# Eight-stage transformer kernel on one core: own rows for each expert choice, and three stages as single programs

## The chip, the cores and the metric

The kernel runs on one core of one Trainium2 chip. The metric is the device time of one execution in microseconds, the median of the runs. Engines are named as in the profile: PE (TensorE), DVE (VectorE), ACT (ScalarE), POOL (GpSimd) and SP (SyncE, which here only issues DMAs).

## The reference

Four sequences of 1024 tokens with 128 features (4096 tokens, float32) run through eight layers, each added to its input after a layer norm:

```python
x = x + state_space_scan(layernorm(x))
x = x + ffn(layernorm(x)) # x @ int4(W) + bias + (x @ a) @ b
x = x + multi_query_attention(layernorm(x)) # 16 heads of 64, causal
x = x + ffn(layernorm(x))
x = x + single_head_attention(layernorm(x)) # one head of 128, causal
x = x + moe_layer(layernorm(x))
x = x + full_attention(layernorm(x)) # 16 heads of 8, 1024 keys, no mask
x = x + moe_layer(layernorm(x))
```

`int4(W)` is `clip(round(W / s), -8, 7) * s` with `s = max|W| / 7` over the whole matrix. `moe_layer` is a small attention across the four sequences and 8 experts:

```python
h = hidden + attention(ln(hidden)) @ proj # 4 x 4 causal, 16 heads of 8
top_p, top_i = top_k(softmax(ln(h) @ router), 2) # two choices a token
# each expert takes its first 1280 tokens; the others of it are dropped
exp_out = gelu(tokens_of_expert @ w1) @ w2 # 128 -> 512 -> 128
h = h + sum over the two choices of top_p * exp_out
```

## The kernel before, in words

The activations stay in SBUF as `X`, 128 partitions by 32 tiles (of 128 tokens) by 128 features. `program` (L2748) runs eight stages one after the other; `end_stage` closes each with a barrier of all engines, so nothing overlaps from one stage to the next. Each engine has its own instruction list and they meet by semaphores. The row statistics for the next layer norm are gathered while a stage writes X (`row_moments`, bn_stats, L154), and `stream_stats` turns them into `rstd` and `shift` at the start of a stage, in a block of its own.

**Feed-forward**, `ffn` (L197), runs twice. The weights' largest magnitude comes from a DVE maximum along each row and POOL's `partition_all_reduce` (L230); DVE then quantizes (L241 to L249) and waits for that first. Then 8 groups of 4 tiles, in a loop with two buffers: DVE norms (L194), PE transposes (L285), ACT copies them to `uT` (L311), PE multiplies ones by the bias into PSUM (L296) and adds the product with `weff` on top (L298), DVE adds that to X (L265) and gathers stats.

**Single-head attention**, `causal_single` (L1271), loops over four batches on every engine. A batch begins with norms (L1310), their transposes (L1374) and the projections Q, K and V (L1378, L1381, L1385), and has 8 query tiles (units): scores of 128 to 1024 keys (L1396), a mask added by the product of an identity and `hide` in float32 (L1399), maximum (L1319), exp (L1360), transposes of the probabilities (L1413), DVE's copy of them into one buffer `pT` (L1333), output (L1418), and the add to X (L1339). Scores are made one unit ahead, within the batch only.

**Experts**, `experts` (L1450), runs twice. The front part makes QKV with the layer norm's weight folded into the matrix and its bias into a bias that DVE and POOL add (L1805, L1669), the 4 x 4 attention (products L1532 and L1536), the projection, and the routing: logits, the two choices (L1872 to L1880), counts by expert, and the place of each choice. POOL sends each token's row by indirect DMA to its two slots of `rows_in` in DRAM (L1657). SP then stores X itself into `sums` (L1584). The expert loop reads 1280 rows of `rows_in` per expert (10 tiles), turns them, and does hidden layer (L2142), gelu and output (L2130). DVE scales the outputs by the gate into `y` (L1979), and POOL adds them to `sums` with 10 indirect DMAs:

```python
pool.wait_ge(s["stored"], 16 * CT * e)
...
pool.indirect_dma_start(
    out=ex.sums, out_offset=bass.IndirectOffsetOnAxis(ap=place[:, u, t:t + 1], axis=0),
    in_=y[:, u, t, :], in_offset=None, compute_op=ALU.add).then_inc(s["stored"], 16)
```

Since two experts may add to the same token, POOL waits before each expert until all sends of the one before have landed. DVE's first operation on the place table (L1965) waits for the same. At the end SP loads `sums` back into X (L1594), or copies it to `out` in the last stage (L1597).

**Full attention**, `full_attention` (L2203), has 32 units (4 batches by 8 pairs of heads) of 16 steps (L2642 and L2654 scores, L2554 maxima, L2485 exp, L2671 output). The preparation of Q and K for the first batch is done in three groups of position tiles, `GROUPS_OF_ROW0`, the last by POOL in `heads`; POOL also turns the maxima of each unit into rows of Q (`maxima`, L2371), which SP transposes into `QM`. PE's output waits for `prepared` 3. DVE takes a unit's output from PSUM, a reciprocal (L2533) and two multiplies (L2537). Work of the next batch (norm on POOL, U, V) stands at fixed units, and SP turns all its Q and K pairs at once in unit 6.

## Time and profile before

| what | us |
|---|---|
| median of three runs | 3007.55 |
| lowest, highest | 3004.88, 3016.77 |
| the profiled execution, its own time | 3010.34 |
| its span | 3008.6 |
| scan | 0 to 309.3 |
| feed-forward, first and second | 309.3 to 355.65, 1200.1 to 1246.7 |
| multi-query attention | 355.65 to 1200.1 |
| single-head attention | 1246.7 to 1451.8 |
| experts, first and second | 1451.8 to 1834.9, 2626 to 3008.6 |
| full attention | 1834.9 to 2626 |

The stages' bounds are where the first instruction of the next one starts. The mean granted clock of PE was 0.899 of full speed. Busy times are of the engines' own instructions; an idle time comes with what ended it.

### The profile page before, as it was taken

The page shows a single profiled execution, that of the slowest core. Times are in us where ns is not written, and L with a number is a line of the kernel's source. Part 1 is how long each engine was busy: PE and PEld are TensorE (multiplying, and loading weights), DVE is VectorE, ACT ScalarE, POOL GpSimd, SP SyncE. Part 2 cuts the span into 40 slices and gives each one's busy share as a digit, 9 for nine tenths or more (in the row PEclk, how much of TensorE's full clock was granted, in tenths as well). Part 3 has the DMA queues.
Part 4 walks back from the last instruction along what each step waited for, and adds up shares of the span by engine and source line. Part 5 has one row for each costly group of instructions (what it writes and reads, how often), then busy time and mean ns, then how long its engine had stood idle before and what let it go on. Part 6 is the DMA issues. An engine that isn't in the chain of part 4 may idle for free. (4 is left out here: it accounts for less than half of the span.)

```text
span 3008.6 us, 42088 instructions
## 1 busy us (share of the span) xinstructions
PE 2395.2 (80%) x15767; PEld 1166.5 (39%) x15808; DVE 2019.2 (67%) x3897; ACT 1491.7 (50%) x1959; POOL 943.9 (31%) x852
## 2 busy tenths in 40 slices
PE   6887589999999997667654882799999999864785
PEld 2332334344444443445543660122223222254564
DVE  7999567767776776543672225799989999577221
ACT  6775166556556453112332221477777778741221
POOL 4655010101100110000164664471432600145566
PEclk8999699999999999798776995799999999976897
DMA  3000000000000000000013432203040030001443
GB/s 111 1 0 0 17 1 1 1 1 1 1 1 1 1 1 2 3 0 0 17 36 98 78 52 58 53 12 68 12 71 12 16 68 15 16 25 35 111 77 62
DMA packets 179551, 85.25 MB, mean 28 GB/s; under 512 B 110424, under 2 KB 171488, under 8 KB 179296
## 3 DMA queue, kind: packets, MB, share of 16 engines
q1 hardware_dynamic: 152224, 63.54, 9.1%
q0 software_dynamic: 27136, 19.15, 4.5%
q8 instruction: 121, 1.98, 0.3%
q14 instruction: 70, 0.57, 0.1%
HBM read 28.10 MB, written 31.49 MB: 20 GB/s over the span
## 5 line engine op out<-in xcount | busy, mean ns | idle before, releaser
L2554 DVE TENSOR_REDUCE full_mxh<-full_p 128x1 f32<-128x512 f32 x1024 | 624.1, 683 | 62.8 <-PE full_p L2642 62.4
L2485 ACT ACTIVATE full_PT<-full_p 128x1024 f32<-128x1024 f32 x512 | 524.6, 1025 | 202.8 <-PE full_p L2654 195.4
L2642 PE MATMUL full_p<-full_KT,full_QT 48*128 48x512 bf16 x1024 | 365.5, 402 | 27.4 <-issue 18.7
L1068 DVE TENSOR_TENSOR mqa_sums<-mqa_sums,mqa_pT 128x1024 f32<-128x1024 f32 x224 | 309.0, 1420 | 59.5 <-ACT mqa_pT L978 47.1
L2671 PE MATMUL full_pO<-full_PT,full_V 128*9 128x256 f32 x4096 | 322.9, 388 | 24.3 <-POOLq L2387 15.5
L2654 PE MATMUL full_p<-full_QM,full_KT 64*128 64x512 bf16 x1024 | 315.7, 389 | 18.8 <-DMA full_QM<-full_Q 18.7
L978 ACT ACTIVATE mqa_pT<-mqa_pS 128x1024 f32<-128x1024 f32 x224 | 220.9, 1023 | 178.7 <-PE mqa_pS L1233 134.8
L1684 POOL DMA_INDIRECT sums<-moe_y,moe_place x160 | 249.6, 1560 | 157.4 <-DVE moe_y L1979 109.3
L1233 PE MATMUL mqa_pS<-mqa_qT,mqa_kT 128*128 128x512 f16 x1152 | 278.5, 380 | 0.0
L886 POOL TENSOR_TENSOR mqa_q<-mqa_qn,mqa_q 128x1024 f16<-128x1024 f32 x32 | 76.4, 2386 | 637.3 <-DVE mqa_q L1044 637.3
L1777 ACT ACTIVATE moe_QKV<-moe_ps 128x512 f32<-128x512 f32 (+1 forms) x192 | 99.1, 526 | 304.5 <-PE moe_ps L2130 303.0
L1251 PE MATMUL mqa_pO<-mqa_pT,mqa_kv 128*64 128x512 f32 x896 | 217.5, 607 | 0.0
L426 POOL TENSOR_TENSOR scan_dBu<-scan_Bs,scan_du 128x1024 f32<-128x1024 f32 x64 | 150.9, 2361 | 93.6 <-DVE scan_state L524 69.6
L2142 PE MATMUL moe_ps<-moe_W,moe_QKV 128*128 128x128 f32 x1280 | 156.0, 284 | 29.2 <-DVE moe_y L1979 29.2
L1233 PEld LDWEIGHTS mqa_pS<-mqa_qT,mqa_kT 128*128 128x128 f16 x1152 | 102.9, 98 | 186.6 <-issue 64.3
L1657 POOL DMA_INDIRECT rows_in<-moe_X,moe_slot_in x128 | 133.8, 1045 | 98.7 <-DVE moe_slot_in L1914 62.2
L2142 PEld LDWEIGHTS moe_ps<-moe_W,moe_QKV 128*128 128x128 f32 x1280 | 152.4, 199 | 31.2 <-issue 31.1
L524 DVE TENSOR_TENSOR_SCAN scan_state<-scan_dA,scan_dBu 128x1024 f32<-128x1024 f32 x64 | 146.4, 2288 | 17.4 <-ACT scan_dA L620 14.8
L2654 PEld LDWEIGHTS full_p<-full_QM,full_KT 64*128 64x128 bf16 x1024 | 57.1, 94 | 233.9 <-issue 190.5
L1956 DVE TENSOR_SCALAR moe_QKV<-moe_ps,moe_ln2w,moe_ln2b 128x512 f32<-128x512 f32 (+1 forms) x48 | 31.9, 717 | 170.1 <-PE moe_ps L2118 170.0
L2130 PE MATMUL moe_ps<-moe_QKV,moe_W 128*128 128x512 f32 (+1 forms) x384 | 145.9, 537 | 0.0
L2642 PEld LDWEIGHTS full_p<-full_KT,full_QT 48*128 48x128 bf16 x1024 | 89.3, 93 | 131.1 <-DVE full_mxh L2554 109.8
(427 smaller groups left out, 3881.0 us busy)
## 6 DMA issues: line engine op xcount, KB each, us to landing
moe_rows<-rows_in SPq DMA_DIRECT2D x16, 660.0 KB, 6.7
moe_W<-in_moe_w SPq DMA_DIRECT2D x32, 256.0 KB, 3.2
rows_in<-zeros SPq DMA_DIRECT2D x20, 264.0 KB, 4.9
sums<-X SPq DMA_DIRECT2D x8, 512.0 KB, 6.5
sums<-moe_y,moe_place POOLq DMA_INDIRECT x160, 3.3
X<-in_x SPq DMA_DIRECT2D x4, 512.0 KB, 6.2
rows_in<-moe_X,moe_slot_in POOLq DMA_INDIRECT x128, 2.3
X<-sums SPq DMA_DIRECT2D x4, 512.0 KB, 5.1
```

What stands on the lines that cost most here:

```text
L426: pool.tensor_tensor(dBu[:, n % 2, :], Bs[:, n % 2, :], du[:, b % 2, :], ALU.mult)\
L978: act.activation(exps(g, half).rearrange("p a c -> p (a c)"), pS[:, half].rearrange("p a c -> p (a c)"), ACT.Exp, scale=16.0 / UNIT ** 2). ...
L1068: dve.tensor_tensor(total, total, exps(g, half), ALU.add).then_inc(s["summed"], 1)
L1233: ins = pe.matmul(pS[:, half, c, :], kT[:, b % 2, v, bass.ts(kt, P)], qT[:, qt, HB * half + 4 * c:HB * half + 4 * c + 4, :].rearrange("p h ...
L1251: ins = pe.matmul(pO[64 * par:64 * par + 64, half, :], kv[:, b % 2, kt, DH:2 * DH], exps(g, half)[:, par, :], start=(kt == 0), stop=(kt == ...
L1684: pool.indirect_dma_start(out=ex.sums, out_offset=bass.IndirectOffsetOnAxis(ap=place[:, u, t:t + 1], axis=0), in_=y[:, u, t, :], in_offset ...
L2142: ins = pe.matmul(ps[:, 6 + m % 2, bass.ts(j, D)], hT[:, f, bass.ts(t0 + j, P)], W2[:, u, f, :], start=(f == 0), stop=(f == FC - 1))
L2485: act.activation(PT[:, j % 4, :], p2[:, 2 * (j % 2):2 * (j % 2) + 2, :].rearrange("p a c -> p (a c)"), ACT.Exp).then_inc(s["exped"], 1)
L2554: dve.tensor_reduce(mxh[:, u % 2, j // 2, 1 - j % 2, half:half + 1], bank_of(key), AX.X, ALU.max)\
L2642: pe.matmul(bank_of(key), QT[rows, b % 2, pr, bass.ts(qt, P)], KT[rows, b % 2, pr, bass.ts(half, 512)], start=True, stop=True).then_inc(s[ ...
L2654: ins = pe.matmul(p2[:, 2 * par + half, :], KT[rows, b % 2, pr, bass.ts(kt, P)], QM[rows, u % 2, bass.ts(half, 512)], start=True, stop=True)
L2671: ins = pe.matmul(pO[32 * c:32 * c + DH + 1, bass.ts(part, 256)], V1[:, b % 2, kt, 2 * pr + par, :], PT[:, (2 * kt + par) % 4, 512 * half ...
```

## The change

**Feed-forward.** One program without a separate block for the stats. The maximum over the partitions comes from two PE transposes with small DVE steps between, and no POOL reduction. The bias is loaded broadcast to all partitions and added to X by POOL, group by group, once the group is normed. No bias product. DVE norms the even groups, ACT the odd ones; three PSUM buffers and four buffers for norms.

```diff
-                pool.partition_all_reduce(top[:], amax[:], P, RMAX).then_inc(allmax, 1)
+                for g in range(GROUPS):
+                    wait_normed(pool, g)
+                    pool.tensor_tensor(group(g), group(g), bias_row[:].rearrange("p (o d) -> p o d", o=1)
+                                       .to_broadcast([P, GT, D]), ALU.add).then_inc(s["based"], 1)
...
-                    pe.matmul(pY[:, u, :], ones[:], bias4[:], start=True, stop=False, skip_group_check=True)
...
+                norm(0)
+                dve.wait_ge(s["row_made"], 1)
+                step(dve.tensor_reduce(biggest[:], pA[0:1, 0:P], AX.X, ALU.max))
+                dve.tensor_copy(wide[:], biggest[:].to_broadcast([1, P])).then_inc(s["widened"], 1)
+                norm(2)
```

**Single-head attention.** One list of 32 units for all batches, scores two units ahead, across batches. The halves of U, Q, K and V of the next batch are side work in four units of the batch before, in two PSUM banks `pX` that they share with the outputs; ACT takes them all in halves of 512. POOL norms batches 1 to 3. `hide` and its identity are bf16, `pT` has two buffers.

```diff
+                for u in range(UNITS):
+                    turns(u)
+                    if u + 2 < UNITS:
+                        scores(u + 2)
+                    for key in side[u]:
+                        make(key)
+                    make(("O", u, 0))
...
+                for u in range(UNITS):
+                    copy_turned(u)
+                    if u + 2 < UNITS:
+                        biggest(u + 2)
+                    if u > 0:
+                        add_output(u - 1)
```

PE's list at the start of the units, in `causal_single`, before (`pS` are scores and projections, `pTp` turned probabilities and V, `pO` outputs):

```order
L1374 MATMUL single_pS<-ident,single_nrm 128x128 x8
L1378 MATMUL single_pS<-single_uT,single_Wq 128x512 x2
L1381 MATMUL single_pS<-single_uT,single_Wk 128x512 x2
...
L1385 MATMUL single_pTp<-single_Wv,single_uT 128x128 x8
L1396 MATMUL single_pS<-single_kT,single_qT 128x128
L1399 MATMUL single_pS<-single_hide,ident 128x128
L1396 MATMUL single_pS<-single_kT,single_qT 128x256
L1399 MATMUL single_pS<-single_hide,ident 128x128
...
L1413 MATMUL single_pTp<-ident,single_probs 128x128
L1418 MATMUL single_pO<-single_V,single_pT 128x128
L1396 MATMUL single_pS<-single_kT,single_qT 128x384
L1399 MATMUL single_pS<-single_hide,ident 128x128
```

and now (`pX` are the two shared banks):

```order
L1431 MATMUL single_pS<-single_kT,single_qT 128x128
L1433 MATMUL single_pS<-single_hide,identb 128x128
L1431 MATMUL single_pS<-single_kT,single_qT 128x256
L1433 MATMUL single_pS<-single_hide,identb 128x128
L1441 MATMUL single_pTp<-ident,single_probs 128x128
L1431 MATMUL single_pS<-single_kT,single_qT 128x384
L1433 MATMUL single_pS<-single_hide,identb 128x128
L1409 MATMUL single_pX<-single_uT,single_Wq 128x512
L1409 MATMUL single_pX<-single_uT,single_Wk 128x512
L1419 MATMUL single_pX<-single_V,single_pT 128x128
L1441 MATMUL single_pTp<-ident,single_probs 128x128 x2
L1431 MATMUL single_pS<-single_kT,single_qT 128x512
```

Scores of the second and third unit come ahead of work that waits for the first and second, and Q, K of the batch's second half stand between units.

**Experts.** `sums` becomes `parts`, with 2 x 4096 rows and one spare row for each slot of an expert. The send is a plain store; each parity of experts has its own semaphore for it, and only the use of the same half of `y` and `place` two experts later waits. `parts` is zeroed by 16 DMAs at the start of the stage, and X is not stored. At the end 8 loads bring the two halves, in quarters, and DVE adds both to X; the last stage stores X to `out`. The rows of an expert are loaded in three pieces. The layer norm's weight and bias are applied by ACT when it takes the turned rows, so W is not scaled, the bias row and its adds go away, and DVE takes 4 of the 16 QKV banks by copy and ACT 12. A product moves from POOL to DVE, two strided reductions become pairwise operations, and on PE the transposes of the attended rows stand ahead of the counts of the row before.

```diff
+                for k in range(WIPES):
+                    to = ex.parts[4 * P * k:4 * P * (k + 1), :].rearrange("(p t) d -> p (t d)", p=P)
+                    sp.dma_start(to, core.zeros[:, 0:4 * D]).then_inc(s["wiped"], 16)
...
-                    if e == 0:
-                        pool.wait_ge(s["base_stored"], 16 * BATCH)
-                    else:
-                        pool.wait_ge(s["stored"], 16 * CT * e)
...
-                                out=ex.sums, out_offset=bass.IndirectOffsetOnAxis(ap=place[:, u, t:t + 1], axis=0),
-                                in_=y[:, u, t, :], in_offset=None, compute_op=ALU.add).then_inc(s["stored"], 16)
+                                out=ex.parts, out_offset=bass.IndirectOffsetOnAxis(ap=place[:, u, t:t + 1], axis=0),
+                                in_=y[:, u, t, :], in_offset=None).then_inc(stored[u], 16)
...
+                for q in range(4):
+                    sp.dma_start(HA[:, NJ * q:NJ * q + NJ, :], part_rows[0][:, NJ * q:NJ * q + NJ]).then_inc(fetched[q], 16)
+                    sp.dma_start(odd[:, q].rearrange("p (t d) -> p t d", d=D), part_rows[1][:, NJ * q:NJ * q + NJ]).then_inc(fetched[q], 16)
```

**Full attention.** The groups of the first batch are smaller at the start; PE's output waits for V alone; the maxima of unit 1 come ahead of the third group's parts; SP's turns of the next batch come two pairs per unit; ACT copies a unit's output to SBUF, DVE inverts there at step 8 of the next unit, POOL does the two multiplies; projections of U and V are spread over more units; ACT norms batch 1, POOL the others in unit 6 of two batches before.

```diff
-        GROUPS_OF_ROW0 = ((0, 4), (4, 10), (10, 16))
+        GROUPS_OF_ROW0 = ((0, 2), (2, 8), (8, 16))
...
                         if pr == 0:
-                            pe.wait_ge(s["prepared"], 3 + b)
+                            pe.wait_ge(s["v_made"], b + 1)
...
+                    if u > 0:
+                        if pr == 1 and b > 0:
+                            wait_made(pool, ("Z", b - 1, 1))
+                        scale(u - 1)
+                    if 0 < u < UNITS - 1:
                         maxima(u + 1)
```

POOL's list in the first unit of `full_attention`, around the third group, before (`full_mx` and `full_mr` are the maxima of a unit, `full_sq` and `full_qkv` the work on lengths):

```order
L2284 TENSOR_TENSOR full_qkv<-full_qkv,full_rs 128x8x48 x2
L2288 TENSOR_TENSOR full_qkv<-full_qkv,full_wqk 128x8x48
L2299 CAST full_Q<-full_qkv 128x48x8 x3
L2301 TENSOR_TENSOR full_sq<-full_qkv,full_Q 128x3x8x16
L2299 CAST full_K<-full_qkv 128x48x8 x3
L2301 TENSOR_TENSOR full_sq<-full_qkv,full_K 128x3x8x16
L2307 CAST full_Q<-full_sq 128x48x8 x2
L2308 TENSOR_TENSOR full_Q<-full_sq,full_Q 128x48x8
L2307 CAST full_K<-full_sq 128x48x8 x2
L2308 TENSOR_TENSOR full_K<-full_sq,full_K 128x48x8
L2392 TENSOR_SCALAR full_nrm<-X,rstd,shift 128x128 x8
L2371 TENSOR_SCALAR full_mx<-full_mx 128x16
```

and now:

```order
L2348 TENSOR_TENSOR full_qkv<-full_qkv,full_rs 128x8x64 x2
L2352 TENSOR_TENSOR full_qkv<-full_qkv,full_wqk 128x8x64
L2439 TENSOR_SCALAR full_mx<-full_mx 128x16
L2440 CAST full_Q<-full_mx 128x16
L2441 TENSOR_TENSOR full_mr<-full_mx,full_Q 128x16
L2442 CAST full_Q<-full_mr 128x16
L2443 TENSOR_TENSOR full_Q<-full_mr,full_Q 128x16
L2363 CAST full_Q<-full_qkv 128x64x8 x3
...
L2372 TENSOR_TENSOR full_Q<-full_sq,full_Q 128x64x8
L2371 CAST full_K<-full_sq 128x64x8 x2
L2372 TENSOR_TENSOR full_K<-full_sq,full_K 128x64x8
L2505 TENSOR_TENSOR full_Z<-full_OS,full_osum 128x4x16 x2
```

The operations on the maxima of unit 1 (L2371 before, after the third group and the norms of the next batch; L2439 to L2443 now) stand ahead of the third group's casts, and the two multiplies `full_Z` of unit 0 come behind them.

DVE's list at the start of `ffn` before, after the stats:

```order
L238 TENSOR_REDUCE ffn_amax<-ffn_W 128x1
L241 RECIPROCAL ffn_inv<-ffn_top 128x1
L242 TENSOR_SCALAR ffn_scale<-ffn_top 128x1
L243 RECIPROCAL ffn_inv<-ffn_scale 128x1
L245 TENSOR_SCALAR ffn_q<-ffn_W,ffn_inv 128x128
L246 TENSOR_SCALAR ffn_q<-ffn_q 128x128
L247 TENSOR_SCALAR ffn_q<-ffn_q,ffn_scale 128x128
L249 TENSOR_TENSOR ffn_weff<-ffn_q,ffn_pW 128x128
L194 TENSOR_SCALAR ffn_nrm<-X,rstd,shift 128x128 x8
```

and now:

```order
L194 TENSOR_REDUCE ffn_amax<-ffn_W 128x1
L182 TENSOR_SCALAR ffn_nrm<-X,rstd,shift 128x128 x4
L197 TENSOR_REDUCE ffn_biggest<-ffn_pA 1x1
L198 COPY ffn_wide<-ffn_biggest 1x128
L182 TENSOR_SCALAR ffn_nrm<-X,rstd,shift 128x128 x4
L201 COPY ffn_top<-ffn_pA 128x1
L202 TENSOR_SCALAR ffn_scale<-ffn_top 128x1
L203 RECIPROCAL ffn_inv<-ffn_scale 128x1
L204 TENSOR_SCALAR ffn_q<-ffn_W,ffn_inv 128x128
L205 TENSOR_SCALAR ffn_q<-ffn_q 128x128
L206 TENSOR_SCALAR ffn_q<-ffn_q,ffn_scale 128x128
L208 TENSOR_TENSOR ffn_weff<-ffn_q,ffn_pW 128x128
```

The norms of the first groups are in between the steps of the exchange, where nothing stood.

## Rows read from the trace of the kernel before

**Rows 1.** Page of the profile, part 1: busy time of each engine
```profile
PE 2395.2 (80%) x15767; PEld 1166.5 (39%) x15808; DVE 2019.2 (67%) x3897; ACT 1491.7 (50%) x1959; POOL 943.9 (31%) x852
```

**Rows 2.** Windows: stretch, its length, busy time by engine, clock, DMA share, GB/s
```profile
309.30:355.65 46.35, 30.01 (x114) 18.57 (x114) 27.08 (x99) 4.78 (x8) 0.57 (x2) 0.67 0.01 2
1250.00:1450.00 200.00, 134.34 (x720) 96.57 (x720) 85.07 (x228) 38.66 (x76) 0.50 (x2) 0.90 0.00 0
1451.80:1610.00 158.20, 79.37 (x454) 70.75 (x454) 113.05 (x321) 49.61 (x108) 80.18 (x78) 0.66 0.10 33
1915.00:2626.00 711.00, 670.06 (x6384) 189.10 (x6384) 630.66 (x1144) 554.44 (x579) 207.21 (x301) 0.98 0.19 33
```

**Rows 3.** Page, part 5: costliest groups, busy, mean ns, idle before and releaser
```profile
L2554 DVE TENSOR_REDUCE full_mxh<-full_p 128x1 f32<-128x512 f32 x1024 | 624.1, 683 | 62.8 <-PE full_p L2642 62.4
...
L1684 POOL DMA_INDIRECT sums<-moe_y,moe_place x160 | 249.6, 1560 | 157.4 <-DVE moe_y L1979 109.3
...
L1657 POOL DMA_INDIRECT rows_in<-moe_X,moe_slot_in x128 | 133.8, 1045 | 98.7 <-DVE moe_slot_in L1914 62.2
```

**Rows 4.** Timeline of DVE, feed-forward: start, busy, group, idle before
```profile
320.17 0.17 DVE L241 RECIPROCAL ffn_inv<-ffn_top 128x1 f32<-128x1 f32 x1 [5.92 <-POOL ffn_top L230]
...
345.31 0.68 DVE L265 TENSOR_TENSOR X<-X,ffn_pY 128x512 f32 x1
346.14 0.98 DVE L154 BATCH_NORM_STATS2 stats<-X  x4
```

**Rows 5.** Timeline of PE, feed-forward
```profile
330.01 2.07 PE L296 MATMUL ffn_pY<-ffn_bias,ffn_ones 1*128 1x512 f32 x2
...
334.88 2.07 PE L296 MATMUL ffn_pY<-ffn_bias,ffn_ones 1*128 1x512 f32 x2
```

**Rows 6.** Timeline of single-head attention, one batch's head
```profile
1399.21 1.65 DVE L154 BATCH_NORM_STATS2 stats<-X  x8 [0.26 <-DVE X L1339]
...
1414.11 0.39 PE L1396 MATMUL single_pS<-single_kT,single_qT 128*128 128x128 f32 x2
```

**Rows 7.** Groups by line, single-head attention, 1250 to 1450 us
```profile
L1418 PE MATMUL single_pO<-single_V,single_pT 128*128 128x128 f32 x288 | 40.6, 286 | 40.2 <-DVE single_pT L1333 40.2
...
L1399 PE MATMUL single_pS<-single_hide,ident 128*128 128x128 f32 x64 | 12.3, 274 | 0.0
```

**Rows 8.** Line 1965, DVE, four starts of experts
```profile
L1965 DVE TENSOR_SCALAR moe_filled<-moe_number,moe_count x4: 232/232/233, 1710.6 to 1779.7; 128x10 f32<-128x10 f32 x4
```

**Rows 9.** Timeline of PE, first two experts of the first expert stage
```profile
1638.46 9.10 PE L2142 MATMUL moe_ps<-moe_W,moe_QKV 128*128 128x128 f32 x80
...
1657.77 1.50 PE L2142 MATMUL moe_ps<-moe_W,moe_QKV 128*128 128x128 f32 x12
```

**Rows 10.** Timeline, end of the first expert stage
```profile
1801.63 0.61 DVE L1979 TENSOR_SCALAR moe_y<-moe_ps,moe_gate 128x128 f32<-128x128 f32 x2 [0.66 <-PE moe_ps L2142]
...
1823.74 1.76 SPq L1594 DMA_DIRECT2D X<-sums  x4
1827.58 6.28 DVE L154 BATCH_NORM_STATS2 stats<-X 128x6 f32<-128x128 f32 x32 [25.34 <-DMA X<-sums]
1834.93 0.34 SPq L2322 DMA_DIRECT2D full_W<-in_full_wqkv_t  x1
```

**Rows 11.** Groups by line of DVE, 1451.8 to 1640 us
```profile
L1949 DVE TENSOR_TENSOR X<-X,moe_HA 128x1024 f32<-128x1024 f32 x4 | 4.7, 1234 | 0.0
```

**Rows 12.** Timeline of PE, full attention, first output product
```profile
1915.53 1.04 PE L2671 MATMUL full_pO<-full_PT,full_V 128*9 128x256 f32 x8 [15.50 <-POOLq L2387]
```

**Rows 13.** Groups by line of DVE, 1915 to 2626 us
```profile
L2537 DVE TENSOR_TENSOR full_Z<-full_p,full_osum 128x64 f32<-128x64 f32 x64 | 11.4, 219 | 1.1
...
L2533 DVE RECIPROCAL full_osum<-full_p 128x16 f32<-128x16 f32 x32 | 8.2, 258 | 28.4 <-PE full_p L2622 27.3
```

**Rows 14.** Waits, 1835 to 2626 us: total, times, longest
```profile
PE full_p L2654 <- DMA full_QM<-full_Q: 18.7, 6, 3.9
```

**Rows 15.** Line 1872, DVE: durations least, median, greatest
```profile
L1872 DVE SCALAR_TENSOR_TENSOR moe_cand<-moe_dist,moe_e x8: 224/846/4550, 1493.6 to 2766.7; 128x64 f32<-128x64 f32 x8
```

849 lines of the change are left out of this document (464 added, 385 removed).

## The prediction

> **What bounds the kernel now.** I read the busy times first. TensorE is busy 2395 of 3008.6 us and VectorE 2019 [rows 1], but a share over the whole span says little, since the stages have different limits; so the table of windows comes next [rows 2]. The feed-forward stage has PE at 30.0 and DVE at 27.1 of 46.35 us, at a granted clock of 0.67: nobody is full, the two take turns. Single-head attention has PE 134.3 and DVE 85.1 of 200 us, and again nobody is full. The first 158 us of the expert stage are DVE's (113.0 busy, PE 79.4). Full attention is different: PE 670.1 and DVE 630.7 of 711 us, so there is little slack there. The costliest groups name what each stage repeats [rows 3]: the row maxima of full attention (L2554), and on POOL the accumulating sends to `sums` (L1684, 1.56 us each) beside the plain sends to `rows_in` (L1657, 1.05 us in the mean). Then I went stage by stage.
>
> Times are summed against the profiled execution, 3010.3 us (span 3008.6 and 1.7 around it). The median of the three runs, 3007.55, lies 2.8 below; the forecast is put down by that.
>
> **Feed-forward, twice.** DVE sits 5.92 us waiting for the all-partition maximum, until 320.17 [rows 4]. The change puts two PE transposes and two small DVE operations there (I take 3 us by the 0.17 us of such a DVE operation and hops to PE and back), and four of the eight first norms go into that gap. The weights are ready at about 318.4 and PE has its first uT 5 to 6 us sooner than now. Then the groups: the product of ones and bias takes 2.07 us of a period of 4.87 at the low clock (330.01 to 334.88) [rows 5]. Without it a period of 3.1 is left, for four groups 12.6 us. When the clock rises DVE becomes the limit: its add 0.68 and its stats 0.98 [rows 4] with gaps make 1.8 a group, 7.1 for four; ACT takes half of the norms, POOL adds the bias to X ahead. 318.4 + 0.6 + 12.6 + 7.1 and 2.9 for the last group's drain is 341.6, against 355.65: **14 us each, 28 in all**. Ends: 11 each if the clock stays low to the end, 18 if DVE's 1.67 a group bounds it from the start.
>
> **Single-head attention.** Before, each of the four batches has a serial head: from its stats and norms at 1399.21 to the first score at 1414.11, 14.9 us [rows 6]. In the units PE waits 40.2 us for DVE's copies of the turned probabilities ahead of L1418 [rows 7]. The change makes one list of 32 units, scores two ahead, and the projections of the next batch between the units of this one. PE's work: 134.3 less the mask product L1399 (12.3 us for 64 at float32; with a bf16 identity I put 2) is 124 at a clock of 0.90 [rows 2, 7], 112 at full clock. PE now has few gaps, so I take 113. On top: 12 side places (four per following batch) at about 1 us each for the copy behind them, 12; in the two longest units of a batch DVE's copy and maximum outlast PE's work by 2.1 in sum, 8.5 for four batches; other waits 6; start of the first batch 11; last unit's tail 3.4. Sum 154 against 205.1: **51 us**. Ends: 30 if the clock stays 0.90 and each side place costs twice that; 68 if the copies are covered and only start and tail remain.
>
> **Experts, twice.** Front part: eight weight and bias operations and the bias adds of QKV leave DVE (POOL loses its 4.5 us add) and go to ACT. DVE's 113.0 of 158.2 [rows 2] would allow 9 us; but the choice waits for a chain through ACT, which gets the work, so 4. Ends 0 and 9. Row loads in three chunks let the first expert start 0.8 sooner.
> Loop: DVE waits for the landed sends of the expert before at each start, and these starts are (1779.7 - 1710.6)/3 = 23.0 us apart [rows 8]. Nine accumulating sends of 1.56 with a gap of 0.3 are 16.8 of it; the rest is the landing and the wait for the first y. Each choice now has its own row, no two sends touch one row, and the waits are only between experts of one parity. A plain send (L1657) takes 1.05 in the mean [rows 3], 1.35 with its gap of 0.3, 13.5 for ten. Then PE is the limit: its unhindered period is 1657.77 - 1638.46 = 19.3 us [rows 9]. Between the same start and the last product at 1801.6 [rows 10] lie seven periods and 9.1 us; at 19.3 that ends 19.3 us sooner (20.6 in the last stage, by the same count).
> Tail: the last sends are stored 22.1 us after PE ends (1801.6 to 1823.74) [rows 10]. Now ten plain sends lag far less: about 10.3. Gain 11.8 and 10.5.
> Read-back: before, 11.2 us from the load (1823.74) to the next stage (1834.93) [rows 10]. Now there are eight loads in place of four, and for each quarter two DVE adds of 1.234 [rows 11] and a quarter of the stats (6.28/4): 5 for the first pair, 4 x 4.1, 1 for the end, 22.4. So 11.2 are lost, and 15.3 in the last stage, where the stores to `out` now follow the adds (24.5 against 9.2). The zeroing of `parts` and the dropped copy of X lie beside the front, where the DMA share is 0.10 [rows 2], and end long before the first send into `parts`; uncovered, the 8.4 MB of zeros would cost some 45 us by the pace of the read-back (2 MB in at most 11.2), so they must be covered, and 158 us are there for it.
> 4 + 0.8 + 19.3 + 11.8 - 11.2 is 24.7, and 4 + 0.8 + 20.6 + 10.5 - 15.3 is 20.6: **45 us**. Ends: 25 (no gain in front, a period of 20.5) and 60 (9 in front, adds half hidden under landings).
>
> **Full attention.** At 1915.53 PE starts after 15.50 us idle [rows 12]. It waited for POOL, which prepares all three groups of positions before it gives V free and before it makes the maxima of unit 1. The change makes the first group smaller (2 of 16 tiles, not 4; 4 us sooner), sets the maxima ahead of the last group's second half, and lets the product wait for V alone. The new QM of unit 2 waits on the SP queue behind turns, so I give 1.5 back: 18. Per unit DVE loses 8.2 + 11.4 us over 32 units (reciprocal from PSUM and two multiplies) and keeps a shorter reciprocal from SBUF, for which I leave 5: 14 [rows 13]. The V projections and the SP transposes are spread instead of coming in a burst, which touches the 18.7 us in which PE waits for QM [rows 14]: 10. PE cannot go below its 670 us, so of these 24 I take 18. ACT gets a copy per unit; it is busy 554 of 711 [rows 2]. **36 us**, ends 12 and 45.
>
> 28 + 51 + 45 + 36 = 160. 3010.3 - 160 - 2.8 = **2847 us**.
>
> **The rivals.**
> (A) POOL and DVE get in each other's way. DVE's L1872 of 128x64 takes from 0.224 to 4.55 us, the long ones beside POOL's work [rows 15]. The change gives POOL the bias adds of both feed-forwards, the norms of three batches, and two multiplies a unit in full attention, all beside a busy DVE. If the eight bias adds delay DVE by their length (7 us a stage) and the norms and multiplies by 10 in all, 24 are lost: 2871. For it speaks the spread of L1872, against it that DVE's reads from PSUM keep their 683 ns beside POOL [rows 3]. 12 in 100.
> The Trainium skill, page "SBUF — State Buffer", section "SBUF: two separate sides", has this as a rule: one port pair is shared, whichever of DVE (in a two-port mode, or with two SBUF inputs) and GpSimd starts first holds it for its whole instruction. By that rule the 24 us would be owed in full and the sum would be 2871; the spread of L1872 agrees with it.
> (B) The plain scatter is no cheaper, the change does not do what it says: the period stays 23.0, since the sends take 1.56 whatever they do. The loop's 40 and the tail's 22 go while the read-back's 26 are still paid; beside 2847 that is 62 more: 2909. Against it: L1657 sends rows of nearly the same size in 1.05 [rows 3]. 7 in 100.
> (C) The new pipelines of single-head and full attention are bound by their own waits (two PSUM tiles for the side work, DVE's copies, order on SP), and give half: 43 less: 2891. For it: the copies' wait of 40.2 us is on an engine whose work is not made less. 15 in 100.
> (D) Slower than before. In full attention POOL now has each unit's two multiplies, which wait for DVE's reciprocal at step 8, in the same queue ahead of the maxima that give QM, on which PE's maxima product (L2654) waits. If QM comes late by t in each of 31 units, the time is 2847 + 31 t, slower than before from t = 5.2; at 6.5 it is 3049. Against it: POOL is busy only 207 of 711 us [rows 2]. 3 in 100.
>
> **How the numbers follow.** The forecast's case has 63 in 100. Its own terms run from 2847 + 55 to 2847 - 50 if all ends fell together; they do not, so about 35 either way. The range takes in A and C and, of B, about half: **2800 to 2910**. A measurement of this kernel can tell a change of about 0.5%, 15 us, from none. Only D, and A, B and C together, come near no change: faster 0.97, same 0.01, slower 0.02.
>
> **What would show it.** Feed-forward stages of 32 us; single-head 154 with PE's clock above 0.95 and PE's wait for DVE's copies near 20 in all; starts of experts 19.3 apart, sends of about 1.0; the last products to the next stage 33 us; no idle of 15 us in full attention's first unit, and PE waiting for QM under 10. Wrong would be: sends of 1.5 (B), POOL's bias adds longer than 2 us with DVE idle beside them (A), PE idle ahead of side products over 20 us (C), a wait for QM in each unit (D).

## The result, and the profile after

| | before | after |
|---|---|---|
| median of 4 runs, us | 3011.3 | 2793.9 |
| lowest, highest | 3004.9, 3016.8 | 2792.5, 2796.2 |
| span of the profiled execution | 3008.6 | 2791.4 |

The ratio is 0.928, with a 95% interval of 0.926 to 0.930. The forecast was 2847 with a range of 2800 to 2910: the sign was right, but the gain was 217 us and not 160, the time lies 6 us below the range, and in two stages a mechanism of the forecast did not hold. By stages (bounds are the first DMA of each stage, as before):

| stage | before | after | gain | forecast |
|---|---|---|---|---|
| feed-forward, two | 46.3 + 46.6 | 29.3 + 29.3 | 34.4 | 28 |
| single-head attention | 205.1 | 144.8 | 60.2 | 51 |
| experts, first | 383.2 | 348.3 | 34.9 | 24.7 |
| experts, second | 381.8 | 346.8 | 35.0 | 20.6 |
| full attention | 791.9 | 739.4 | 52.5 | 36 |

The busy times of the page, part 1, and three of its costliest groups, part 5, which answer to [rows 1] and [rows 3]:

```profile
PE 2320.7 (83%) x15744; PEld 1134.9 (41%) x15744; DVE 1989.0 (71%) x3793; ACT 1532.9 (55%) x2071; POOL 876.0 (31%) x942
```

```profile
L2653 DVE TENSOR_REDUCE full_mxh<-full_p 128x1 f32<-128x512 f32 x1024 | 623.1, 681 | 32.7 <-PE full_p L2744 32.4
...
L1721 POOL DMA_INDIRECT parts<-moe_y,moe_place x160 | 153.2, 957 | 186.1 <-DVE moe_y L2027 142.2
...
L1703 POOL DMA_INDIRECT rows_in<-moe_X,moe_slot_in x128 | 130.9, 1022 | 93.6 <-DVE moe_slot_in L1961 56.4
```

DVE's maxima keep their length (683 and 681 ns). The plain send of an expert's outputs, L1721, takes 0.96 us where the accumulating one took 1.56. The windows that answer to [rows 2]:

```profile
309.15:338.40 29.25, 16.78 (x100) 14.62 (x100) 25.22 (x85) 10.78 (x24) 10.03 (x8) 0.68 0.02 6
1212.14:1356.90 144.76, 115.15 (x688) 83.90 (x688) 76.87 (x215) 45.81 (x100) 10.85 (x26) 0.96 0.01 2
1356.95:1502.00 145.05, 77.65 (x452) 69.24 (x452) 105.29 (x315) 55.25 (x116) 69.50 (x76) 0.69 0.19 64
1767.60:2444.60 677.00, 653.87 (x6385) 189.58 (x6384) 612.72 (x1083) 563.07 (x612) 237.57 (x381) 1.00 0.20 35
```

Columns are the stretch, its length, busy time by engine (PE, its weight loads, DVE, ACT, POOL), PE's granted clock as a share of 2.4 GHz (the lower level, 1.2 GHz, is 0.5), DMA share and GB/s. Feed-forward is now DVE's: 25.2 busy of 29.3 us. In single-head attention PE has 115 of 145 us, at a clock of 0.96 in place of 0.90. Full attention after its first output has a length of 677 us in place of 711, and its clock stands at 1.00 in place of 0.98. PE's busy time there fell from 670 to 654 us although it does the same matmuls; this is the line that the forecast did not foresee.

The start of the feed-forward, timeline (start, us, engine, group, idle before):

```profile
314.67 2.55 POOL L162 TENSOR_TENSOR X<-X,ffn_bias_row 128x512 f32<-128x512 f32 x2 [24.29 <-DVE ffn_nrm L182]
314.83 1.18 DVE L198 COPY ffn_wide<-ffn_biggest 1x128 f32<-1x128 f32 x1
...
315.94 2.12 DVE L182 TENSOR_SCALAR ffn_nrm<-X,rstd,shift 128x128 f32<-128x128 f32 x4
...
319.53 1.19 DVE L205 TENSOR_SCALAR ffn_q<-ffn_q 128x128 f32<-128x128 f32 x1
...
328.77 2.50 POOL L162 TENSOR_TENSOR X<-X,ffn_bias_row 128x512 f32<-128x512 f32 x2 [3.81 <-DVE ffn_nrm L182]
...
329.32 0.87 DVE L120 BATCH_NORM_STATS2 stats<-X 128x6 f32<-128x128 f32 x4
330.12 0.67 DVE L189 TENSOR_TENSOR X<-X,ffn_pY 128x512 f32<-128x512 f32 x1
```

DVE's copy of one row (314.83) takes 1.18 us and the second quantizing step (319.53) 1.19; both lie beside POOL's adds of the bias. DVE's add, which reads PSUM, and its stats take 0.67 and 0.87 even beside such adds (329.32, 330.12).

Single-head attention by line, answering to [rows 7]:

```profile
L1419 PE MATMUL single_pX<-single_V,single_pT 128*128 128x128 f32 x288 | 38.7, 280 | 10.9 <-DVE single_pT L1335 10.4 <-DVE X L1344 0.5
...
L1409 PE MATMUL single_pX<-single_uT,single_Wq 128*128 128x512 f32 x16 | 9.7, 692 | 2.1 <-DVE X L1344 2.1
...
L1433 PE MATMUL single_pS<-single_hide,identb 128*128 128x128 bf16 x32 | 7.0, 219 | 0.0
...
L1406 PE MATMUL single_pX<-ident,single_nrm 128*128 128x128 f32 x32 | 5.7, 316 | 13.6 <-ACT single_nrm L1364 10.8 <-DVE X L1344 2.8
```

PE's idle before the outputs is 10.9 us in place of 40.2. In front of the side products (Q here; K and V are alike) stand 2.1, 1.8 and 2.6 us, and 2.8 in front of the transposes for U (L1406), 9.3 in all. The 10.8 us ahead of L1406 are the start of the stage, 5.9 of them behind its bound (first product at 1218.03, stage from 1212.14). The mask product takes 7.0 in place of 12.3.

The expert loop, PE, answering to [rows 9], and the end of the first expert stage, answering to [rows 10]:

```profile
2618.93 9.10 PE L2196 MATMUL moe_ps<-moe_W,moe_QKV 128*128 128x128 f32 x80
...
2638.30 1.87 PE L2196 MATMUL moe_ps<-moe_W,moe_QKV 128*128 128x128 f32 x15
```

```profile
1673.05 0.61 DVE L2027 TENSOR_SCALAR moe_y<-moe_ps,moe_gate 128x128 f32<-128x128 f32 x2 [0.66 <-PE moe_ps L2196]
...
1682.73 0.34 SPq L1640 DMA_DIRECT2D moe_HA<-parts  x1
...
1705.27 0.34 SPq L2386 DMA_DIRECT2D full_W<-in_full_wqkv_t  x1
```

The period is 2638.30 - 2618.93 = 19.4 us in the loop itself, where it was 19.3 only where nothing held PE up, and 23.0 from expert to expert. The last y is made at 1673.05, the loads start 9.7 us later (22.1 before) and the stage ends 22.5 us after that (11.2 before). The first turned rows of the stage:

```profile
1516.09 2.00 PE L2172 MATMUL moe_ps<-ident,moe_rows 128*128 128x128 f32 x8 [27.22 <-DMA moe_rows<-rows_in]
```

That is 159.1 us after the stage's start, and was 171.9: the front part is 12.8 us shorter (13.7 in the second stage), forecast 4.8.

Full attention's first output, answering to [rows 12], and PE's waits in that stage, answering to [rows 14]:

```profile
1767.60 1.04 PE L2773 MATMUL full_pO<-full_PT,full_V 128*9 128x256 f32 x8
```

```profile
PE full_pO L2773 <- ACT full_OT L2570: 7.7, 24, 0.5
...
PE full_p L2744 <- DVE full_mxh L2653: 4.7, 9, 0.7
...
PE full_p L2728 <- POOL full_Z L2505: 3.0, 4, 1.4
PE full_p L2756 <- DVE full_mxh L2653: 0.8, 1, 0.8
```

and of the kernel before, from the same view as [rows 14]:

```profile
PE full_p L2642 <- DVE full_mxh L2554: 8.6, 11, 1.4
```

The idle of 15.5 us is gone: the first output comes 62.3 us after the stage's start, 80.6 before. No wait for QM is left on PE (18.7 before), its wait for DVE's maxima went from 8.6 us to 4.7 and 0.8, and 3.0 us for POOL's multiplies are new.

### The profile page after: what moved, and what is told of

The parts are those of the page before. It is cut to its first block and busy times, and to the rows that moved or that the text cites. A ratio compares the mean times of both kernels' runs of the same rounds, so it can differ in the third digit from the quotient of the medians.

```text
span 2791.4 us, 41723 instructions
## 1 busy us (share of the span) xinstructions
PE 2320.7 (83%) x15744; PEld 1134.9 (41%) x15744; DVE 1989.0 (71%) x3793; ACT 1532.9 (55%) x2071; POOL 876.0 (31%) x942
## 3 DMA queue, kind: packets, MB, share of 16 engines
q1 hardware_dynamic: 157920, 73.50, 10.8%
## 5 line engine op out<-in xcount | busy, mean ns | idle before, releaser
L2653 DVE TENSOR_REDUCE full_mxh<-full_p 128x1 f32<-128x512 f32 x1024 | 623.1, 681 | 32.7 <-PE full_p L2744 32.4
L2588 ACT ACTIVATE full_PT<-full_p 128x1024 f32<-128x1024 f32 x512 | 524.1, 1024 | 131.7 <-PE full_p L2756 119.5
L2744 PE MATMUL full_p<-full_KT,full_QT 48*128 48x512 bf16 x1024 | 349.7, 395 | 20.4 <-issue 15.6
L2756 PE MATMUL full_p<-full_QM,full_KT 64*128 64x512 bf16 x1024 | 310.1, 383 | 0.8 <-DVE full_mxh L2653 0.8
L1721 POOL DMA_INDIRECT parts<-moe_y,moe_place x160 | 153.2, 957 | 186.1 <-DVE moe_y L2027 142.2
L2196 PE MATMUL moe_ps<-moe_W,moe_QKV 128*128 128x128 f32 x1280 | 145.6, 275 | 0.0
L2196 PEld LDWEIGHTS moe_ps<-moe_W,moe_QKV 128*128 128x128 f32 x1280 | 144.3, 192 | 0.1
```

Source lines behind the costliest of these rows:

```text
L2196: ins = pe.matmul(ps[:, 6 + m % 2, bass.ts(j, D)], hT[:, f, bass.ts(t0 + j, P)], W2[:, u, f, :], start=(f == 0), stop=(f == FC - 1))
L2588: act.activation(PT[:, j % 4, :], p2[:, 2 * (j % 2):2 * (j % 2) + 2, :].rearrange("p a c -> p (a c)"), ACT.Exp).then_inc(s["exped"], 1)
L2653: dve.tensor_reduce(mxh[:, u % 2, j // 2, 1 - j % 2, half:half + 1], bank_of(key), AX.X, ALU.max)\
L2744: pe.matmul(bank_of(key), QT[rows, b % 2, pr, bass.ts(qt, P)], KT[rows, b % 2, pr, bass.ts(half, 512)], start=True, stop=True).then_inc(s[ ...
L2756: ins = pe.matmul(p2[:, 2 * par + half, :], KT[rows, b % 2, pr, bass.ts(kt, P)], QM[rows, u % 2, bass.ts(half, 512)], start=True, stop=True)
```

## The experiments

Each kernel is the changed kernel with the edit shown, and times are to be compared with its 2793.9 us, and, more finely, its stage lengths in the profile. With the same code, the feed-forward stages repeat within 0.1 us, the first expert stage lies between 347.8 and 349.5 us, the second between 345.3 and 347.8, single-head attention between 143.6 and 146.6, and full attention between 739.4 and 742.8; so a difference of 2 us in an expert stage, of 3 in an attention stage, or of 4 in the whole, can be chance.

### f1_burst: the transposes of Q and K in one burst

```diff
-                    first = u - 6
...
-                        turn(b, 2 * k)
-                        turn(b, 2 * k + 1)
+                    if u % NP_ == 6 and u // NP_ + 1 < BATCH:
...
+                        for k in range(NP_):
+                            turn(b, k)
```

> The changed kernel, with the 16 transposing DMAs of the next batch's Q and K issued at once behind unit 6, as before the change. Theory (clock): each late QM costs PE its wait and then some 10 us at the lower of the two clock levels; before the change the full attention's stretch after the first output was 711.3 us with PE idle 41 and busy 670, now 677.0 with 23 and 654. With the burst back PE waits for QM about 2.5 to 4 us after each of the three bursts, 8 to 10 us in all, and the granted clock falls behind each: the stretch becomes 690 to 697 us, 13 to 20 more than now, of which the waits alone explain only half. Rival (only the waits count): 8 to 10 us more, with PE's busy time unchanged at 654.

Measured 2810.9 us, 17.0 more, and the stage 758.6, 19.2 more. PE's wait for QM and the window after the first output:

```profile
PE full_p L2754 <- DMA full_QM<-full_Q: 11.7, 4, 4.0
```

```profile
1767.60:2464.00 696.40, 663.46 (x6386) 191.38 (x6385) 614.12 (x1083) 564.76 (x612) 238.66 (x382) 0.98 0.20 34
```

The waits came back with 11.7 us, and PE's busy time rose from 653.9 to 663.5 for the same matmuls. The stretch is 19.4 us longer: 9.8 of it are idle time of PE (32.9 against 23.1; some small waits got shorter) and 9.6 are busy time at the slower clock (0.98 in place of 1.00). The same is to be seen in the kernel before, around its late QM at 2004.2 (2.85 us idle) and 2067.9 (2.61 us): two stretches of 10 us ahead of them and the 10 us behind each.

```profile
1985.00:1995.00 10.00, 9.29 (x91) 2.67 (x88) 9.93 (x19) 8.23 (x9) 8.98 (x13) 1.00 0.00 0
2004.60:2014.60 10.00, 9.98 (x92) 2.49 (x88) 8.86 (x17) 7.73 (x8) 7.29 (x5) 0.83 0.00 1
2055.00:2065.00 10.00, 10.00 (x104) 2.60 (x102) 9.96 (x19) 8.41 (x9) 1.27 (x5) 1.00 1.00 193
2068.60:2078.60 10.00, 9.98 (x86) 2.24 (x84) 8.19 (x16) 7.02 (x8) 0.00 (x0) 0.74 0.01 2
```

Ahead of the idle the granted clock is 1.00, the upper of the two levels; behind it the mean is 0.83 and 0.74, so part of the 10 us ran at 1.2 GHz; by an estimate from these means 3.4 and 5.2 us of them, less than the "some 10 us" of the expectation. By the ratio of this run, 19.2 / 11.7 = 1.64, the 18.7 us of waits before the change were worth 30.7 us, an estimate. The theory stands, and the rival (waits alone) is out; 19.2 is the stage's own difference, of which up to 3 can be chance.

### f2_vwait and f3_groups: the start of full attention

f2_vwait:

```diff
+                parts(0, *third)
                 maxima(1)
-                parts(0, *third)
...
-                            pe.wait_ge(s["v_made"], b + 1)
+                            pe.wait_ge(s["prepared"], 3 + b)
```

> The changed kernel with PE's first output in full attention waiting for the third group of positions again, and POOL making that group's parts ahead of the maxima of unit 1. From the stage's start to the first output lay 80.6 us before and 62.3 now. Theory: this wait is most of the 18.3; with it back the first output comes 10 to 14 us later (the group is larger now, 8 tiles not 6), PE idles that long, and the clock falls behind the idle stretch, for 2 to 5 us more: 12 to 18 us slower. Rival: the 18.3 come from the smaller first group, and the wait costs under 5.

Measured 2814.5, and the stage 759.8, 20.4 more. The first output:

```profile
1786.78 1.04 PE L2773 MATMUL full_pO<-full_PT,full_V 128*9 128x256 f32 x8 [18.79 <-POOLq L2457]
```

It stands 81.2 us after the stage's start, with the idle of 18.8 us before it; 1.5 us of the 20.4 follow behind it, where the clock was 0.89 over 20 us (0.94 over 19 without the stall). That is above the 12 to 18 expected. The idle is larger than the 15.5 before the change; that the third group's eight tiles are the reason was not tried.

f3_groups:

```diff
-        GROUPS_OF_ROW0 = ((0, 2), (2, 8), (8, 16))
+        GROUPS_OF_ROW0 = ((0, 4), (4, 10), (10, 16))
```

> The changed kernel with the three groups of positions as before, 4, 6 and 6 tiles. Theory: DVE's preparation of the first group takes 3 to 4 us longer before the first score can be made, and all else follows it: 3 to 4 us slower. Rival: the first score waits for the loads or the projections instead, and the size of the first group changes under 1 us.

Measured 2797.4, 3.5 more. The stage is 743.4, 4.0 more, which alone could be chance, but PE's first score stands 35.3 us after the stage's start in place of 32.3. The first output comes 2.7 us later (65.1 us after the start). The two parts were forecast with 14 and 4. Undone one at a time they delay the first output by 18.9 and 2.7 us, more together than the 18.3 gained: with the new, larger third group the wait is dearer than it was. So both parts are real, but how the 18.3 divide between them is known only roughly (15.5 of idle before the change, about 3 for the first group).

### m1_add, m2_wait, m3_both: what made the expert loop slow

```diff
-                                in_=y[:, u, t, :], in_offset=None).then_inc(stored[u], 16)
+                                in_=y[:, u, t, :], in_offset=None, compute_op=ALU.add).then_inc(stored[u], 16)
```

> The changed kernel, whose sends of expert outputs accumulate into their own rows again instead of storing. Theory (the wait was the bound, not the price of a send): a send takes 1.56 instead of 0.96, ten are 18.6 us, still under PE's 19.3 of an expert, so the expert loop keeps its length within 1 us; only the tail behind PE's last product grows from 9.7 to about 15 to 17 us, in both stages: 11 to 14 us slower in all. Rival (the price of a send decides): the loop's period goes to 21 or more, 8 x 2 us a stage in addition, over 40 us slower in all.

Measured 2855.3, 61 more, and the two stages 30.3 and 31.0 longer: the theory fell, and the rival's size is right. A send takes 1.56 us again. Its rows, PE's typical wait in the loop, and DVE's wait on the place table (total, times, longest):

```profile
L1721 POOL DMA_INDIRECT parts<-moe_y,moe_place x160: 1553/1557/1615, 1535.0 to 2828.9; - x160
```

```profile
1581.03 3.48 PE L2196 MATMUL moe_ps<-moe_W,moe_QKV 128*128 128x128 f32 x16 [3.44 <-DVE moe_y L2027]
```

```profile
DVE moe_filled L2012 <- DMA parts<-moe_y,moe_place: 37.3, 6, 7.3
```

The period is back at 1627.34 - 1604.26 = 23.1 us by the starts of POOL's first send of two experts. I had left out that the sends stand in a ring with DVE: DVE makes the place table of expert e + 1 only when the sends of expert e - 1 have landed, since both use the same half, and only behind that table it makes the y of expert e, for which POOL waits. So a period is ten sends, their landing (3.3 by the page of the profile), the table and the first y, however much room POOL alone would have under PE's 19.3: POOL sits idle 4.75 us between two experts, the landing and 1.45 for table and y. With plain sends the same ring is, by estimate, 12.3 for the sends, 2.2 for their landing and 1.45, 16 us, which fits under PE. Whether accumulating sends would fit too, with the table's wait taken out by one more buffer, was not tried. The prediction had counted "Nine accumulating sends ... the landing and the wait for the first y", and that reading was right; my expectation for this run was not.

m2_wait:

```diff
+                    if e > 0:
+                        pool.wait_ge(stored[1 - u], 16 * CT * ((e + 1) // 2))
```

> The changed kernel, plain sends, but POOL waits before each expert until all sends of the expert before have landed, as before the change. Theory: a plain expert's chain is 12.6 us of sends plus a landing of 2.2 and the next y, all under 19.3, so the wait costs nothing in the loop: within 2 us of the changed kernel. Rival: the wait itself is what cost 3.7 us an expert, and the loop grows by over 20 us a stage.

Measured 2796.0, 2.1 more, and the stages 0.9 longer and 0.7 shorter: the wait that the diff removes cost nothing by itself. The ring says why, and also that this run tests little: DVE makes the y of expert e behind the table of e + 1, which already waits for the landed sends of e - 1, so POOL's own wait can bind only for the last expert. The kernel before had the same table wait (L1965). What the change gives up is thus a wait that DVE keeps.

m3_both has both edits.

> Both at once: accumulating sends and the wait for the expert before, in the new rows. Theory: 18.6 us of sends and 3.3 of landing behind one another are over PE's 19.3, so the period goes back toward 22 to 23 us and each stage is 20 + 6 us longer: 40 to 55 us slower in all. If it stays near the first of these runs, then neither was the bound, and what made the old loop slow was the place table's wait on DVE, which is not undone here.

Measured 2865.6, 71.7 more, so above the 40 to 55 expected, since the price alone is 61. The two stages are 35.0 and 34.7 us longer, 4.7 and 3.6 more than with the price alone. POOL waits itself only once in the first stage, ahead of the last expert:

```profile
POOL parts L1723 <- DMA parts<-moe_y,moe_place: 2.0, 1, 2.0
```

The two edits take back all that loop and tail had gained (32.7 and 32.8 us, see below), and nearly all of that is the price of a send. What the change buys here is the cheaper kind of send; the rows of its own are needed for it to be correct.

### m4_counts, m5_reduce, m6_takes, m8_front, m7_loads: the front of the expert stage

m4_counts, m5_reduce and m6_takes:

```diff
                 def attended_then(r):
+                    counts(r - 1)
                     turn(("C", r, 0))
                     turn(("C", r, 1))
-                    counts(r - 1)
```

```diff
-                        step(dve.tensor_tensor(both[:], E[:, r, 0:2 * RT], E[:, r, 2 * RT:4 * RT], op))
...
+                    step(dve.tensor_reduce(dst[:], E[:, r, 0:(r + 1) * RT].rearrange("p (t x) -> p x t", x=RT), AX.X, op))
```

```diff
-        taken_by_dve = [m for m in range(16) if m < 8 and m % 2 == 0]
+        taken_by_dve = [m for m in range(12)]
```

> The changed kernel with PE's order in the front part of the expert stage as before: the counts of row r-1 ahead of the transposes of the attended row r. The front part measured 12.8 us shorter than before a stage, against 4.8 forecast. Theory (order on PE): before, PE waited 7.4 and 5.8 us for DVE's choice in front of work that was ready; putting the order back makes the front 5 to 8 us longer a stage, 10 to 16 in all. Rival (DVE's work is the bound: 113 us before, 105 now): the order costs under 2 us a stage, and the 8 us come from DVE's lighter list.

Measured 2795.6; the two stages are 1.0 and 0.9 us longer, which can be chance. The theory (PE's order) fell. In the profiles the time that PE saves by the order turns up as a longer wait for DVE's normed rows a little later (17.5 us ahead of L2077 with the new order, 11.7 with the old), which points at DVE as the limit.

> The changed kernel with the strided reductions over the keys (maximum and sum of the small attention) back in the expert stages, in place of pairwise operations. PE's order turned out to cost 1 us a stage, so the 8 us a stage of front part that I did not forecast must come from DVE. Theory: three maxima took 2.0 us and three sums 2.0 us before, nearly all on DVE's critical list; pairwise they take under half, so this gives back 1 to 3 us a stage. Rival: no change, the reductions lie beside waits.

Measured 2798.1; the stages are 1.8 us longer and unchanged, no more than chance; whether the reductions are worth 1 us stays open.

> The changed kernel with DVE taking 12 of the 16 QKV banks from PSUM by plain copy, ACT 4, as before in number (without the bias adds). Theory: DVE's list bounds the front of the expert stage; 8 more copies of about 0.69 us make it 4 to 6 us longer a stage, 8 to 12 in all. Rival (the chain through ACT bounds it, as the prediction had it): ACT loses as much work, and the stage stays within 2 us or gets shorter.

Measured 2803.0, 9.1 more, but the stages themselves are 2.0 and 3.5 us longer, 5.5 in all, under the 8 to 12 of the theory and over the 4 of its rival; 3.5 us of the rest stand in full attention, which the edit does not touch. (The edit also moves the copies between the lists of DVE and ACT to match.) DVE with more work and ACT with less made the stage longer, so DVE is the limit and not the chain through ACT.

m8_front has these three and POOL's product of row 1 back:

```diff
-    POOL_PRODUCTS = {1: (), 2: (0,), 3: (0,)}
+    POOL_PRODUCTS = {1: (0,), 2: (0,), 3: (0,)}
```

> The changed kernel with four parts of the front of the expert stage undone together: PE's order of counts, the pairwise reductions, DVE's share of the QKV banks, and POOL's product of row 1. Alone the first three gave back 2, 2 and 5.5 us in the two stages. Theory (they lie on one list, DVE's, and add up): 9.5 plus 2 for the product, whose time on POOL is twice DVE's: 8 to 13 us in all. Rival (each is hidden by another, together they open a wait): over 16 us. What is left of the 25 us by which both front parts got shorter then belongs to what is not undone: the bias row and its adds.

Measured 2802.0, 8.1 more, at the lower end of what was expected; the stages themselves are 4.1 and 2.1 us longer, 6.2 in all, hardly more than m6_takes alone. Up to PE's last count more is to be seen: in the first stage it comes 137.4 us after the start, against 131.7 in the changed kernel and 142.1 before, so the four parts are 5.6 us of 10.4; in the second the three are 136.7, 132.9 and 143.9, so they are 3.8 of 11.1. Left for what is not undone are 4.7 and 7.3 us. DVE's busy time up to that count goes the same way: 106.5 before, 98.6 in the changed kernel, 104.4 here (first stage).

What is not undone is above all the bias row with its adds, which was not tried by itself. The trace of the kernel before shows one way in which it cost more than its own length, in the first expert stage:

```profile
1525.64 4.51 POOL L1669 TENSOR_TENSOR moe_QKV<-moe_QKV,moe_qkvbias 128x2048 f32<-128x2048 f32 x1
1527.72 2.53 DVE L1872 SCALAR_TENSOR_TENSOR moe_cand<-moe_dist,moe_e 128x64 f32<-128x64 f32 x1
```

DVE's small operation takes 2.53 us beside POOL's bias add and 0.224 at the least [rows 15]. This operation and its two neighbours of the same size (L1874, L1881) take 8.1 and 10.2 us in the two stages before, 5.4 and 5.3 in the changed kernel, and 6.5 and 6.6 in m8_front. So 1.6 and 3.6 us of the 4.7 and 7.3 lie in these three operations. DVE and POOL getting in each other's way, a rival that the prediction held against the new kernel, had been slowing the old one here.

m7_loads:

```diff
-                    for c, (t0, n) in enumerate(CH):
...
+                    sp.dma_start(rows[:, e % 2], ex.rows_in[e * CAP:(e + 1) * CAP, :].rearrange("(t p) d -> p t d", p=P))\
+                      .then_inc(rows_loaded[e % 2][0], 16)
```

> The changed kernel with the rows of an expert loaded by one DMA instead of three. Between the last counts on PE and the first turned rows lay 29.8 us before and 27.4 now. Theory: the three pieces are the whole of that 2.4; with one DMA the first expert starts 2 to 2.5 us later a stage, 4 to 5 us in all. Rival: it comes from POOL's sends ending sooner, and the loads give under 1 us a stage.

Measured 2800.3; the stages are 2.6 and 2.7 us longer, 5.3 in all. Some 1.6 us of it in each lie ahead of the first turned rows (28.8 in place of 27.2 idle), the rest behind. It was forecast with 0.8 a stage.

### s1_one: scores one unit ahead

```diff
                 scores(0)
-                scores(1)
                 for u in range(UNITS):
+                    if u + 1 < UNITS:
+                        scores(u + 1)
                     turns(u)
-                    if u + 2 < UNITS:
-                        scores(u + 2)
```

and the same on ACT and DVE.

> The changed kernel with the scores of single-head attention one unit ahead, as before, not two; all else of the new program stays. The stage measures 144.8 us, was 205.1. Theory: with the heads of the batches gone, the depth of two is what takes PE's wait for DVE's copies from 40 to 11 us; one unit ahead gives back 20 to 30 us and the clock falls below its 0.96. Rival (the gain is the vanished heads, 3 x 14.9 and the halves of the start): under 8 us slower.

Measured 2815.7, and the stage 164.3, 19.5 more. PE's idle ahead of the outputs went from 10.9 to 28.4 us. So the depth of two is a third of the stage's gain; the clock did not fall (0.96), against what I expected. The other two thirds, the heads of the batches above all, were not undone in a run.

### p1_nobias, p2_late, p3_act: POOL beside DVE in the feed-forward

p1_nobias leaves out the bias:

```diff
-                    pool.tensor_tensor(group(g), group(g), bias_row[:].rearrange("p (o d) -> p o d", o=1)
-                                       .to_broadcast([P, GT, D]), ALU.add).then_inc(s["based"], 1)
+                    pool.sem_inc(s["based"], 1)
```

> The changed kernel without POOL's adds of the bias to X in the feed-forward stages (the bias is left out of the result). Theory (A, POOL and DVE in each other's way): DVE's copy L198 takes 1.18 us and L204 and L205 0.94 and 1.19 beside these adds, where the same kinds took 0.2 to 0.3 before; without them they fall to 0.2 to 0.3 and each feed-forward stage is 2 to 3 us shorter than its 29.3. Rival: the lengths are those of the operations themselves, and the stage keeps its 29.3.

Measured 2784.4, with the bias missing from the result; the two stages are 24.3 and 24.9 us, 5.0 and 4.4 less. The copy of the row and the second quantizing step:

```profile
314.74 0.22 DVE L197 COPY ffn_wide<-ffn_biggest 1x128 f32<-1x128 f32 x1
...
316.79 0.23 DVE L204 TENSOR_SCALAR ffn_q<-ffn_q 128x128 f32<-128x128 f32 x1
```

0.22 and 0.23 us, in place of 1.18 and 1.19: rival A of the prediction is real in this stage, and dearer than the expected 2 to 3 us.

p2_late:

```diff
                 pool.wait_ge(s["loaded"], 16 * 3)
+                pool.wait_ge(s["weff_made"], 1)
```

> The changed kernel with POOL's first bias add held until the quantized weights are made; nothing is left out. Theory A: DVE's short chain then runs alone and the stage is 1.5 to 2.5 us shorter, as the first add to X comes only 2 us after that point and a POOL add takes 1.25. Rival: the adds become late for DVE's additions, and the stage gets 1 to 2 us longer.

Measured 2789.9; the stages are 26.7 us each, 2.5 less. The chain to the weights is fast now, and the delay moved:

```profile
318.92 4.03 DVE L183 TENSOR_SCALAR ffn_nrm<-X,rstd,shift 128x128 f32<-128x128 f32 x4
322.87 0.68 DVE L190 TENSOR_TENSOR X<-X,ffn_pY 128x512 f32<-128x512 f32 x1
```

DVE's four norms of group 4, from SBUF to SBUF, take 4.03 us beside POOL's adds (1.11 alone), while the add that reads PSUM keeps its 0.68. By the rule of the Trainium skill, page "SBUF — State Buffer", section "SBUF: two separate sides", DVE and GpSimd share one pair of ports and whoever holds it keeps the other out for a whole instruction, if DVE's operation is in a two-port mode or has two SBUF inputs. The trace agrees: the copy of the row and the second quantizing step stretch by 0.96 us each, less than one POOL add (1.25 us), the four norms by 2.9 in all, and the operation with one input in PSUM not at all.

p3_act keeps p2_late's wait and gives the remaining two of DVE's norms to ACT (the lists of DVE and ACT are shown):

```diff
-                norm(4)
-                finish(0)
-                finish(1)
-                norm(6)
-                for g in range(2, GROUPS):
+                for g in range(GROUPS):
...
                 take(2)
+                norm(4)
+                take(3)
                 norm(5)
-                take(3)
                 take(4)
+                norm(6)
+                take(5)
                 norm(7)
-                take(5)
```

> The changed kernel with POOL's bias adds held until the weights are made, and the last two of DVE's four groups of norms in the feed-forward given to ACT. With the adds only held back, the stage took 26.7 us, where DVE's four norms of group 4 took 4.03 us beside POOL's adds against 1.11 alone; without any POOL add the stage took 24.3. Theory A: DVE's additions from PSUM are not slowed by POOL, so with no DVE norm beside POOL's adds the stage takes 23.5 to 24.5 us, and the kernel is 10 to 11 us faster than the changed one. Rival: ACT's list becomes the limit and the stage stays at 26 or more.

Measured 2784.3 us (5 runs, 2783.1 to 2788.9), ratio to the kernel before 0.9245 with an interval of 0.923 to 0.926, below the changed kernel's, 0.926 to 0.930; the two intervals just touch, but the stages are 24.2 us each, 5.0 less where they repeat within 0.1, and as short as without any bias add. DVE's last step of the weights and its first add:

```profile
317.45 0.29 DVE L210 TENSOR_TENSOR ffn_weff<-ffn_q,ffn_pW 128x128 f32<-128x128 f32 x1
319.60 0.69 DVE L191 TENSOR_TENSOR X<-X,ffn_pY 128x512 f32<-128x512 f32 x1 [1.86 <-PE ffn_pY L262]
```

This version beats both kernels, the changed one by 10 us.

## Why the prediction was wrong

**Feed-forward, 28 forecast, 34.4 measured.** The weights were to be ready at 318.4 and were at 321.4, because POOL's adds stretched DVE's chain: rival A, which had 12 in 100, took 5.0 and 4.4 us in the two stages (its own price was 7 a stage). From the weights to the end of the stage the forecast had 0.6 + 12.6 + 7.1 + 2.9 = 23.2 us, and it took 17.0. The mis-sized term is "four groups 12.6 us": three groups were turned and copied before the weights were there, so for these only products were left, and the clock rose meanwhile (four transposes took 1.06 us at 323.28 and 0.70 at 325.84). DVE's fourth add starts at 330.12, 8.7 us behind the weights. From 328.6 on DVE's steps of 1.5 us set the pace, which was put at 1.8.

**Single-head attention, 51 and 60.2.** The six terms of the sum, forecast and measured: PE's work 113 and 115.2 (the mask product in it was put at 2 and takes 7.0), waits for the copies of the long units 8.5 and 10.9, side places 12 and 9.3, other waits 6 and 0.5, start of the first batch 11 and 5.9, tail 3.4 and 3.0. So the mis-sized terms are "other waits 6" and "start of the first batch 11", 5.5 and 5.1 us too much; the start to the first score takes 12.3 us, but 6.5 of these are PE's own work, which the 113 already hold. The side places follow with 2.7.

**Experts, 45 and 69.9.** The loop was sized well (20.3 and 21.7 against 19.3 and 20.6; the prediction's own count, 163.1 - 7 x 19.3 - 9.1, gives 18.9 for the first), and so were the tail (12.4 and 11.1 against 11.8 and 10.5) and the first read-back (lost 11.3 against 11.2). The second read-back lost 10.7, not 15.3, as the first quarter is stored while DVE is at the next. The 8.4 MB of zeros that the prediction weighed are those of both stages; one writes 4.2. The failing step is "the choice waits for a chain through ACT, which gets the work, so 4": the front part gained 12.8 and 13.7, also more than the upper end given for DVE alone, 9, with the 0.8 for the loads. m6_takes shows that DVE's list is the limit and not the chain through ACT, and m4_counts that PE's order held nothing. m8_front gives 5.6 and 3.8 us to the four small parts together (of the single ones only DVE's share of the banks stands clear of chance) and leaves 4.7 and 7.3, in which lies the bias row, with DVE's small operations no longer stretched by POOL's add; m7_loads gives 1.6 to 2.7 a stage to the pieces of the loads. (The parts add up to 34.2 and 35.8 where 34.9 and 35.0 were measured; the 0.7 or 0.8 lies between the first turned rows and the first hidden product.)

**Full attention, 36 and 52.5.** The start gained 18.3 against 18; both of its causes showed in f2_vwait and f3_groups, the division between them only roughly. The failing step is "PE cannot go below its 670 us, so of these 24 I take 18". The 670 were no floor: they held matmuls at the lower clock behind late QMs. The stretch after the first output gained 34.3, 18.1 of it idle time of PE and 16.2 busy time for the same matmuls. By f1_burst, 18.7 us of waits were worth some 31 with what the clock takes; what is left is about 3, within what that estimate can be off. So the waits for QM, put at 10, were sized far too low, and DVE's relief, put at 14, most likely gave little: PE's waits for DVE's maxima fell by only some 3 us, and 3.0 for POOL's multiplies came new. That relief was not undone in a run of its own.

Of the rivals, (B) did not come (a send takes 0.96), nor (C) (9.3 us ahead of side products, not over 20). (D) did not either: POOL waits for DVE's reciprocal in almost every unit, but no wait for QM remains on PE. (A) came in the feed-forward, with 9.4 us of the 24; its other 10, for the norms and the multiplies, no run measured. The five stage sums all erred to the side of a smaller gain, while the range was laid around the sum as if they could err either way.
